# One graph network on one core: earlier row loads, overlapped keys, later sort tables, and gathers that add onto the destination half

## The diff under test

Four edits. (1) The row loads of the edge layer: `load_unit` no longer waits for VectorE's one-hots of the step before last, the semaphores are one for each of the three buffers, `slot_key` has three buffers, and VectorE makes the one-hots of the next step last in its step instead of first. (2) `keys`: VectorE marks chunk c before it splits the weights of chunk c-1, and frees the PSUM bank after its second reading. (3) `sort_tables` runs at the start of L1 instead of before L0, and the split of the edge values behind group 1 of the first L1 pass. (4) ScalarE copies the destination half into the message buffer, and the gathers add onto it (`compute_op=ALU.add`); VectorE's `arrive` is gone. A gather now starts when the copy is made, where it started when the buffer had been summed.

```diff
--- before.py
+++ after.py
...
                        for b, lo, hi in spans for h in range(2) if lo < (h + 1) * HALF and hi > h * HALF])
-    PIECE_AT = [sum(len(now) for now in PIECES[:c]) for c in range(NCH + 1)]
+    LOADS = [sum(3 + (h == 0 and lo == 0) for b, h, lo, hi in now) for now in PIECES]
     UNIT = max(sum(hi - lo for b, lo, hi in now) for now in SUBS)
...
         emsg = [in_room(stream, room(CW), CW).rearrange("p (t d) -> p t d", d=D) for _ in range(MSGS)]
-        q_sb = [in_room(stream, room(CW), CW).rearrange("p (t d) -> p t d", d=D) for _ in range(3)]
         src_t = [in_room(stream, room(TILES + 1), TILES, I32) for _ in range(3)]
...
         key_f = [in_room(stream, room(TILES + 1), TILES) for _ in range(2)]
-        slot_key = [in_room(stream, room((NPP + 1) // 2), NPP, BF16) for _ in range(2)]
+        slot_key = [in_room(stream, room((NPP + 1) // 2), NPP, BF16) for _ in range(3)]
         UW = UNIT * P
...
         run_in = [sem(f"run_in{s}") for s in range(3)]
-        run_free = sem("run_free")
         bc_in = sem("bc_in")
...
         slot_kept = sem("slot_kept")
-        slot_in = sem("slot_in")
-        unit_in = [sem(f"unit_in{s}") for s in range(2)]
+        unit_in = [sem(f"unit_in{s}") for s in range(HRING)]
         unit_hot = sem("unit_hot")
...
         got = [sem(f"got{s}") for s in range(MSGS)]
-        arrived = sem("arrived")
         relu_done = sem("relu_done")
...
             return moves
-
-        LAST_SUB = [max(SUB_AT[c] + n for c in range(NCH) for n, now in enumerate(SUBS[c]) if now[0] == b)
-                    for b in range(NPE)]
...
                         if i >= 3:
-                            sp.wait_ge(run_free, i - 2)
+                            sp.wait_ge(relu_done, (i - 2) * CPB)
                         for tile, of in ((src_t, src_run), (dst_t, dst_run)):
...
                     sp.wait_ge(pparts_rdy, 1)
-                if u >= 2:
-                    sp.wait_ge(unit_hot, u - 1)
                 if u >= HRING:
...
                     if h == 0 and lo == 0:
-                        if b:
-                            sp.wait_ge(unit_slots, LAST_SUB[b - 1] - (NPP // SUB - 1) + 1)
-                        sp.dma_start(slot_key[b % 2], slots_d[b]).then_inc(slot_in, 16)
+                        sp.dma_start(slot_key[b % 3], slots_d[b]).then_inc(unit_in[u % HRING], 16)
                     sp.wait_ge(sorted_out[h], 16 * (b + 1))
...
                         sp.dma_start(tile[u % HRING][0:Q, place].rearrange("p (s r) -> p s r", r=P),
-                                     rows_of(b, h)[i, lo:hi, :].partition_broadcast(Q)).then_inc(unit_in[u % 2], 16)
+                                     rows_of(b, h)[i, lo:hi, :].partition_broadcast(Q)).then_inc(unit_in[u % HRING], 16)
                     sp.dma_start(hot_q[u % HRING][Q:P, place].rearrange("p (s r) -> p s r", r=P),
-                                 rows_of(b, h)[2:VALS, lo:hi, :]).then_inc(unit_in[u % 2], 16)
+                                 rows_of(b, h)[2:VALS, lo:hi, :]).then_inc(unit_in[u % HRING], 16)
                     to += hi - lo
...
                             first = (L1A, L1B).index(k) * GROUPS
-                            if k == L1A:
-                                store_e()
                             load_sort(first // 2 * 3 + 2)
...
                                 load_a(k, g)
+                                if k == L1A and g == 3:
+                                    store_e()
                                 b = (first + g) // 2 * 3
...
                         pool.wait_ge(run_in[j % 3], 32 * (j // 3 + 1))
-                    if c >= MSGS:
-                        pool.wait_ge(s_done, c - MSGS + 1)
+                    pool.wait_ge(q_used, c + 1)
                     for t in range(CHUNK):
...
                         pool.indirect_dma_start(emsg[s][:, t, :], None, tables[L2][:, :],
-                                                bass.IndirectOffsetOnAxis(src_t[j % 3][:, at:at + 1], 0))\
+                                                bass.IndirectOffsetOnAxis(src_t[j % 3][:, at:at + 1], 0), compute_op=ALU.add)\
                             .then_inc(got[s], 16)
...
                     act.wait_ge(q_done, c + 1)
-                    if c >= 3:
-                        act.wait_ge(arrived, c - 2)
-                    act.copy(q_sb[c % 3], ps_q[:, 0:CW].rearrange("p (t d) -> p t d", d=D)).then_inc(q_used, 1)
+                    if c >= MSGS:
+                        act.wait_ge(s_done, c - MSGS + 1)
+                    act.copy(emsg[c % MSGS], ps_q[:, 0:CW].rearrange("p (t d) -> p t d", d=D)).then_inc(q_used, 1)
...
                     if 0 <= c < NCH:
-                        act.wait_ge(arrived, c + 1)
+                        act.wait_ge(got[c % MSGS], 16 * CHUNK * (c // MSGS + 1))
                         act.activation(emsg[c % MSGS], emsg[c % MSGS], ACT.Relu).then_inc(relu_done, 1)
...
-                for c in range(KCH):
+                def mark_far(c):
                     if c % KG == 0:
                         v.wait_ge(node_in[c // KG], 16 * KG * KC)
-                    js = slice(c * KC, (c + 1) * KC)
                     found = node_rows[c].rearrange("p (j t v) -> p j t v", j=KC, v=3)[0:Q, :, :, 0]
...
                     v.tensor_tensor(far, slot_f[0:Q, 0:DEG].unsqueeze(1).to_broadcast([Q, KC, DEG]),
-                                    deg[0:Q, js].unsqueeze(2).to_broadcast([Q, KC, DEG]), ALU.is_ge)
+                                    deg[0:Q, c * KC:(c + 1) * KC].unsqueeze(2).to_broadcast([Q, KC, DEG]), ALU.is_ge)
                     v.drain()
...
                     v.sem_inc(far_rdy, 1)
+
+                def split_weights(c):
                     v.wait_ge(keys_ps, c + 1)
...
                     v.drain()
-                    v.tensor_tensor(rest[0], psum, part[0], ALU.subtract)
+                    v.tensor_tensor(rest[0], psum, part[0], ALU.subtract).then_inc(keys_dve, 1)
                     v.drain()
...
                     v.drain()
-                    v.sem_inc(keys_dve, 1)
+
+                for c in range(KCH + 1):
+                    if c < KCH:
+                        mark_far(c)
+                    if c:
+                        split_weights(c - 1)
...
-                v.wait_ge(e_moved, 16)
-                split(v, [e_pieces[:, i, :] for i in range(3)], e_all[:, :], e_all[:, :], e_split)
                 v.wait_ge(tables_rdy, 4)
...
                         sort_half(a + 1, 0)
+                    if k == L1A and g == 1:
+                        v.wait_ge(e_moved, 16)
+                        split(v, [e_pieces[:, i, :] for i in range(3)], e_all[:, :], e_all[:, :], e_split)
...
                 def unit_hots(u):
-                    v.wait_ge(unit_in[u % 2], 48 * sum(len(PIECES[m]) for m in range(u % 2, u + 1, 2)))
+                    v.wait_ge(unit_in[u % HRING], 16 * sum(LOADS[m] for m in range(u % HRING, u + 1, HRING)))
                     some = slice(0, sum(hi - lo for b, lo, hi in SUBS[u]) * P)
...
                         w = SUB_AT[c] + n
-                        v.wait_ge(slot_in, 16 * (b + 1))
                         if w >= SRING:
...
                         v.tensor_tensor(unit_slot[w % SRING][:, 0:hi - lo, :], slot_f[:, 1:Q + 1].unsqueeze(1).to_broadcast(shape),
-                                        slot_key[b % 2][:, lo:hi].unsqueeze(2).to_broadcast(shape),
+                                        slot_key[b % 3][:, lo:hi].unsqueeze(2).to_broadcast(shape),
                                         ALU.is_equal).then_inc(unit_slots, 1)
...
-                def arrive(c):
-                    v.wait_ge(got[c % MSGS], 16 * CHUNK * (c // MSGS + 1))
-                    v.wait_ge(q_used, c + 1)
-                    v.tensor_tensor(emsg[c % MSGS], emsg[c % MSGS], q_sb[c % 3], ALU.add).then_inc(arrived, 1)
-                    v.drain()
-                    if c % CPB == CPB - 1:
-                        v.sem_inc(run_free, 1)
-
                 for c in range(FIRST, NCH + NORM_STEP + 1):
...
                     if 0 <= c + 1 < NCH:
-                        unit_hots(c + 1)
-                    if 0 <= c + 1 < NCH:
                         local_keys(c + 1)
...
                         slots_of(c + 1)
-                    if 0 <= c < NCH:
-                        arrive(c)
+                    if 0 <= c + 1 < NCH:
+                        unit_hots(c + 1)
                     if g >= 1 and k == NORM_STEP:
...
                     one_hot()
-                    sort_tables()
...
                     if mode == "linear" and k in (L1A, L1B):
+                        if k == L1A:
+                            sort_tables()
                         if k == L1B:
...
```

## The computation

```python
def L0(h):  # mean of neighbours
    return concat([h, segment_sum(h[src], dst) / max(deg, 1)], 1) @ W.T + b
def L1(h, w):  # two rounds with edge weights
    norm = max(segment_sum(w, dst), 1) ** -0.5
    for _ in range(2): h = segment_sum((h * norm)[src] * w, dst) * norm; embs.append(h)
    return mean(embs)
def L2(h, e):  # a message for every edge
    m = relu(concat([h[src], h[dst], e], 1) @ W1 + b1) @ W2 + b2
    return segment_sum(m, dst)
def L3(h):  # two mean convolutions, 64 -> 128 -> 64
    ...
x = layernorm(x + L0(x)); x = layernorm(x + L1(x, edge_weight))
x = layernorm(x + L2(x, edge_weight1)); x = layernorm(x + L3(x))
```

## The kernel as it stood

| | before |
|---|---|
| time, median of 3 executions | 4185.71 us (4168.2 to 4186.21) |
| profiled execution: time, span | 4166.88 us, 4165.1 us |
| TensorE matmul busy | 3327.1 us (80%) |
| VectorE busy | 2262.1 us (54%) |
| ScalarE busy | 1010.2 us (24%) |
| GpSimd busy | 1057.1 us (25%) |
| keys on TensorE | from 224.6 to about 304 us of the span |
| L0's node steps | from about 1228 to 1300 us |
| edge layer | from about 2221 to 3640 us: TensorE busy 1013.7 of 1419 us at a granted clock of 0.75, VectorE 590.1, GpSimd 766.5 |

### One profiled run, no edit

One profiled execution on the slowest core, in us unless ns is written; L12 is line 12 of the kernel. 1 busy time (PEld: TensorE's weight loads), 2 busy tenths in 40 slices (PEclk: granted clock), 3 DMA queues, 4 the chain that ended last, 5 costly groups with the idle time before them and its releaser, 6 DMA issues.

```text
span 4165.1 us, 127249 instructions
## 1 busy us (share of the span) xinstructions
PE 3327.1 (80%) x56384; PEld 3039.7 (73%) x56384; DVE 2262.1 (54%) x3169; ACT 1010.2 (24%) x2184; POOL 1057.1 (25%) x932
## 2 busy tenths in 40 slices
PE   0849999999966988888883777677767777789899
PEld 0748999999956888888882665556556555688899
DVE  8956677676757677677774334434444343411122
ACT  0006777777740000000000111111111111100000
POOL 5575000000000000000005564555555544401100
PEclk9968999999977999999995777778777777799999
DMA  4316777777773999888882333333333433277797
GB/s 123 94 27 202 282 276 286 266 284 273 280 288 143 401 384 388 347 346 351 364 341 85 108 100 110 90 95 115 99 92 92 113 99 98 83 300 291 265 377 321
DMA packets 285690, 904.35 MB, mean 217 GB/s; under 512 B 97944, under 2 KB 162702, under 8 KB 256850
## 3 DMA queue, kind: packets, MB, share of 16 engines
q1 hardware_dynamic: 235802, 857.37, 53.4%
q0 software_dynamic: 35520, 36.44, 6.0%
q10 hardware_dynamic: 13832, 2.70, 0.3%
HBM read 644.17 MB, written 252.83 MB: 215 GB/s over the span
## 4 chain that ended last, share of the span: by engine, by line
PE 58%; issue 18%; DVE 12%; DMA 6%; DVEq 2%; another core or an unknown queue 1%; ACT 1%; POOLq 1%; SPq 1%; POOL 0%; ACTq 0%
PE ps L1333 14%; PE ps L1562 9%; PE ps L1381 6%; PE ps L1306 5%; PE ps L1376 5%; PE ps L1591 5%; PE ps L1594 4%; DMA stream<-a_weights 4%; PE ps L1557 3%; PE ps L1484 2%; DVE operand_room L2218 2%; DVE operand_room L2235 1%; PE ps L1298 1%; DVEq L2243 1%
## 5 line engine op out<-in xcount | busy, mean ns | idle before, releaser
L943 POOL DMA_INDIRECT stream<-table,stream x660 | 766.5, 1161 | 2464.1 <-DMA stream<-dst_run 1833.4
L1333 PE MATMUL ps<-operand_room 64*128 64x50 bf16 (+1 forms) x18750 | 640.9, 221 | 26.6 <-DVE operand_room L1935 15.6
L1333 PEld LDWEIGHTS ps<-operand_room 64*128 64x128 bf16 x18750 | 616.9, 163 | 54.9 <-issue 20.7
L1381 PE MATMUL ps<-stream,node_room 125*64 125x125 f32 x10000 | 574.1, 275 | 48.0 <-DMA stream<-a_weights 40.9
L1381 PEld LDWEIGHTS ps<-stream,node_room 125*64 125x64 f32 x10000 | 552.2, 139 | 58.1 <-DMA stream<-a_weights 46.0
L1054 ACT CAST stream<-ps 128x500 bf16<-128x500 f32 (+2 forms) x700 | 431.2, 633 | 212.0 <-PE ps L1333 173.4
L1054 ACT COPY stream<-ps 128x500 f32<-128x500 f32 (+2 forms) x700 | 422.4, 619 | 0.0
L1181 ACT ACTIVATE node_room<-ps 128x320 f32<-128x320 f32 x300 | 131.5, 438 | 981.0 <-remote 633.5
L1376 PE MATMUL ps<-operand_room,stream 125*125 125x192 bf16 x3750 | 325.1, 249 | 4.4 <-POOLq L579 4.4
L1594 PE MATMUL ps<-edge_room,stream 128*128 128x64 bf16 x3000 | 251.1, 204 | 93.3 <-issue 92.8
L1591 PE MATMUL ps<-operand_room,stream 125*128 125x64 bf16 x3000 | 253.2, 204 | 88.5 <-issue 79.7
(11 more groups left out here) (292 smaller groups left out, 4223.9 us busy)
## 6 DMA issues: line engine op xcount, KB each, us to landing
stream<-a_weights SPq DMA_DIRECT2D x100, 3125.0 KB, 13.9
a_weights<-stream SPq DMA_DIRECT2D x500, 312.5 KB
stream<-a_counts SPq DMA_DIRECT2D x100, 1562.5 KB, 9.1
a_counts<-stream SPq DMA_DIRECT2D x500, 156.2 KB
stream<-sorted_edges SPq DMA_DIRECT2D x80, 781.2 KB
node_room<-sorted_edges SPq DMA_DIRECT2D x40, 781.2 KB
stream<-dst_run SPq DMA_DIRECT2D x20, 1031.2 KB
stream<-table,stream POOLq DMA_INDIRECT x660
```

What stands on the lines that cost most here:

```text
L943: pool.indirect_dma_start(emsg[s][:, t, :], None, tables[L2][:, :], bass.IndirectOffsetOnAxis(src_t[j % 3][:, at:at + 1], 0))\
L1333: ins = pe.matmul(out if step == 0 else out[:, 1:2], low[s][rows_a, :, t], planes[s][rows_a, t // TI, what, :, t % TI], start=step == 0, s ...
L1381: ins = pe.matmul(ps_sum[SUM_BANK[MATRIX[k]][b]][half:half + D, 0:Q], tab_in_of(k)[0:Q, h, :], a[0:Q, h, :], start=h < 2, stop=h >= NPP - 2)
```

## On the chip

The edit saved 2.5% of the run time.

The changed kernel takes 4072.23 us, median of 8 executions (4066.22 to 4087.07), against 4181.89 us of the kernel before measured with it (4165.88 to 4188.26). The ratio is 0.9748, 95% interval 0.9729 to 0.9767: 2.5% faster, 110 us.

What follows compares the result with a forecast made beforehand. It took TensorE and VectorE alternating in the keys, VectorE's edge-value wait before L0, and TensorE's short stops in the edge layer as bounds; 33 + 17 + 15 = 65 us, 4185.7 to about 4120 us, range 4030 to 4220.

Steps and rivals of the forecast that it cites:

- GpSimd's slack: Edge layer: GpSimd has 364.7 us of slack in 1100 us, so gathers that start later and cost slightly more stay hidden.
- the edge layer would give 15 us: Edge layer: earlier loads and the addition taken from VectorE buy little, 15 us at group ends.
- The strongest way to the slower side: Edge layer: accumulating gathers cost half as much again and TensorE's stops grow, 200 us against 50, about 4335 us; slower 0.20.
- earlier row loads buy little: Edge layer: VectorE waits 156.4 us for sorted rows, but TensorE hardly waits for VectorE; part of the 15 us.
- Overlapping mark and split of the keys: Keys stage: a chunk falls from 8.8 to about 4.5 us, nine periods save about 35 us, counted as 33.
- all that follows is chained to it: After the keys stage: everything later moves up with the keys, so 33 us of about 35 count.
- The later sort tables: Before L0: some 20 us go between load and first sum, a few return as VectorE work in L1; net about 17 us.

## Review

### Why the direction was right and the sizes were not

**The main cause of the gain is that TensorE's own time in the edge layer fell, by so much that GpSimd's gathers became the limit: the layer gave 65.3 us of the 95.2 us between the profiled executions (1432.6 to 1367.3 us).** Before, 11 gathers a step went out 1.26 us apart, GpSimd then rested, and TensorE, which was the limit, came to 443 stops of 0.3 to 1.5 us (281 us). Adding gathers hold GpSimd 1.56 us instead of 0.955 and go out 1.87 us apart: 10 such stops (11 us) are left, and TensorE is busy 178 us instead of 410 at its lower clock of 1.2 GHz. With the gathers that add onto a copied half as the only edit, the kernel took 4102.51 us against 4231.96 us of the kernel before on the same chip.

That the pace of the gathers makes the stops is shown. With the addition taken out of the full change and nothing else, they came back (449, 298 us); with small useless writes that held the plain gathers 1.82 us apart they went away (12, 12 us). That the pace also makes the layer shorter is shown only in part. In these two kernels the layer took the same, 1366.4 and 1366.1 us, because the early row loads and the addition moved off VectorE had already brought TensorE, stops and all, to about the length that GpSimd then needs. For the kernel before it follows from TensorE having been the limit there; plain gathers spaced in that kernel, which would show it, were not run.

- *The forecast was that GpSimd's slack (364.7 us in 1100 us) would hide costlier gathers and that the edge layer would give 15 us*, for which it named no row. The costlier gathers did fit: 0.61 us more for each of 660 is 400 us, and GpSimd had waited 446.6 us for TensorE in the whole layer. The step that failed is that TensorE's own time would stay nearly as it was, 23.9 us a step (1432.6 / 60). It fell below the 22.2 us that GpSimd now needs for a step (TensorE is busy 772.7 of 1238 us, 14 us a step), so GpSimd became the limit and the layer gained 65 us.
- *The strongest way to the slower side was that TensorE's stops would grow with the cost of a gather, to 4335 us.* The cost rose by more than was assumed there (0.6 us, not 0.3; half of 0.955 us, as its words had it, would have been 0.48), and the stops shrank. They belong to plain gathers that follow closely, not to the time spent in gathers.
- *The forecast was that earlier row loads buy little, since TensorE hardly waits for VectorE.* Beside adding gathers that is right: with the first edit alone undone the kernel took 4073.81 us against 4077.89 us of the full change on the same chip. Without them it is wrong: on one chip, with plain gathers, the layer took 1488.1 us with late rows and 1392.6 us with early ones, while the stops hardly changed (321 and 313 us). Two thirds of this lie in TensorE's busy time, 983 to 920 us, of which the part at 1.2 GHz fell from 479 to 399 us; why was not isolated. The two edits are substitutes: with plain gathers and early rows the layer took 1392.6 us, with adding gathers and late rows 1356.2 us, and both together end at GpSimd's limit near 1367 us.
- *Overlapping mark and split of the keys was to bring 33 us at the end of the kernel, at 4.5 us a chunk.* The mechanism and its size were right: chunks began 4.5 us apart on average and the keys were done 35.0 us earlier. (Before, the average was 8.4 us, which gives the forecast's 35 us for nine periods; the 8.8 us that it read off one pair of chunks would give 39.) The step that failed is "all that follows is chained to it": the end of the build came only 10.5 us earlier. The other 24 us were lost in the first 130 us of the build, where TensorE waited 11.4 us for GpSimd's operands of L0, and where its granted clock was 0.50 from 280 to 320 us. How the rest beside this one wait divides was not isolated.
- *The later sort tables were to bring 17 us net.* L0's first sum follows the build 25.8 us sooner, and L1 is 4.2 us longer: 21.6 us. The second and third edit alone took 4200.12 us against 4231.96 us, 32 us less, as much as the trace gives both (10.5 + 21.6).

The sum was 33 + 17 + 15 = 65 us and the result 110 us in the medians. The keys gave a third of their term, the tables a quarter more than theirs, and the layer four times its term. The direction would have been right without the layer's surprise, since keys and tables alone gave 32 us. That the time came out within 50 us of the forecast is in part luck: more than half of the gain came through a mechanism that the forecast did not have, and the gathers, from which it feared the loss, brought it.

### What to carry to other kernels

A slower producer on its own engine can disturb the engine it feeds less, as the gathers here did: before an engine with slack is counted as harmless, ask how its bursts lie in time and not only how long they are, and test it by spacing them with useless work. Ask also what comes next: where another engine becomes the limit at once, the gain of the first shows in its trace and not in the time. Two edits that remove the same loss, or that end at the next limit, do not add up; undo each alone in the full change before you keep both. And time won in a stage that several engines feed is kept only up to the next producer, so look for who else is due there.

### What the runs showed of the hardware that was not expected

- A GpSimd gather of 128 rows of 256 bytes holds GpSimd 0.955 us (median), the same gather adding onto its destination 1.56 us.
- Plain gathers 1.26 us apart came with 443 to 546 stops of TensorE of 0.3 to 1.5 us in the layer, at 1.82 us apart with 12. Which resource the two share the runs do not show. In the kernel before, 87% of the time in these stops lay between the first start and the last end of a burst of 11 gathers, which is 66% of the layer, 1% of it in a burst's first 4 us, and none later than 18 us after its start. Of 435 stops 169 came while no packet of the queue of the row loads was on its way, so the loads are not their only source. Nor do they go with the 16 KiB packets of instructions: 22% of the stops began or lay within 3 us after the start of one, which is 26% of the time.
- With the gathers 1.26 us apart TensorE was busy 370 to 479 us of the layer at a granted clock of 1.2 GHz, at 1.82 us or more 178 to 237 us, for the same matmuls.
- Two small writes with a drain behind each, ahead of every gather, put the gathers 4.2 us apart on average; two writes ordered by a semaphore, 1.82 us.
- The kernel before, with plain gathers and late rows, differed between chips (medians of 4172.98 to 4231.96 us); the full change, with GpSimd's pace as the limit, had an edge layer of 1366.8 to 1369.4 us in three profiles on at least two chips.
